# Presummed operands for three ones-products, and a new order of queries and roundings, in a cross-attention and expert kernel

**Trace summary.** The page is one execution under the profiler, slowest core; times in us unless marked ns, Lnnn a source line. Parts: engine busy times, 40 slices in busy tenths (PEclk is TensorE's granted clock), DMA queues, the critical chain, the costliest instruction groups (busy, mean ns, idle before and its releaser), DMA issues.

```text
span 288.8 us, 5488 instructions
## 1 busy us (share of the span) xinstructions
PE 248.4 (86%) x1774; PEld 219.3 (76%) x1776; DVE 219.2 (76%) x625; ACT 182.6 (63%) x463; POOL 173.4 (60%) x210
## 2 busy tenths in 40 slices
PE   7999998879999999999711139999999999999990
PEld 3679897658889899999601026889999999999970
DVE  1456997479899999999677787347898879797641
ACT  2736876444555574675567710786879899999640
POOL 5350442889878888873469927717373837547322
PEclk9999999999999999999955555899999999999997
DMA  7999300000711112122285652303576776823123
GB/s 206 291 313 372 152 2 0 0 0 14 318 39 56 57 36 68 44 75 73 77 313 171 222 204 58 63 1 50 171 199 208 182 281 150 255 47 40 8 28 36
DMA packets 19680, 35.24 MB, mean 122 GB/s; under 512 B 5442, under 2 KB 15042, under 8 KB 17476
## 3 DMA queue, kind: packets, MB, share of 16 engines
q1 hardware_dynamic: 16068, 30.63, 30.8%
q0 software_dynamic: 3584, 4.26, 9.8%
HBM read 28.53 MB, written 6.36 MB: 121 GB/s over the span
## 4 chain that ended last, share of the span: by engine, by line
PE 51%; DVE 22%; POOL 9%; issue 8%; ACT 3%; SPq 3%; DMA 2%; POOLq 1%; DVEq 0%; ACTq 0%
PE bank L723 8%; PE bank L725 5%; PE bank L706 4%; PE bank L707 4%; PE bank L705 4%; DVE hits L985 3%; POOL zq L1409 3%; PE bank L665 3%; DMA tokid<-in_tokid_dram 2%; DVE os L900 2%; POOL root L1400 2%; PE attended L575 2%; SPq L429 2%; PE attended L705 1%; DVE zq L886 1%
## 5 line engine op out<-in xcount | busy, mean ns | idle before, releaser
L1476 POOL DMA_INDIRECT out_dram<-ys,idx x16 | 25.8, 1615 | 39.4 <-DVE ys L1126 37.3
L723 PE MATMUL bank<-w_both,hm_hi 128*128 128x512 f32 x112 | 41.4, 405 | 0.5 <-DVE hm_lo L1099 0.5
L1099 DVE TENSOR_TENSOR hm_lo<-hm,hm_hi 128x512 fp32r<-128x512 f32 x32 | 22.0, 690 | 16.0 <-ACT hm_hi L1318 14.2
L725 PE MATMUL bank<-w_both,hm_lo 128*128 128x256 f32 x128 | 33.3, 280 | 0.0
L1220 ACT ACTIVATE qT<-bank 128x512 f32<-128x512 f32 x16 | 9.6, 598 | 29.0 <-PE bank L566 29.0
L1409 POOL TENSOR_TENSOR zq<-zq,bq 128x512 f32<-128x512 f32 x16 | 24.6, 1538 | 5.1 <-DVE zq L876 5.0
L706 PE MATMUL bank<-xeT_hi,w_hi 128*128 128x256 f32 x96 | 27.2, 283 | 0.0
L705 PE MATMUL bank<-xeT_lo,w_hi 128*128 128x256 f32 x96 | 27.2, 283 | 0.0
L707 PE MATMUL bank<-xeT_hi,w_lo 128*128 128x256 f32 x96 | 27.2, 283 | 0.0
L1454 POOL DMA_INDIRECT xe<-xn_rows,idx x16 | 19.5, 1219 | 10.7 <-DVE idx L1040 5.7
L725 PEld LDWEIGHTS bank<-w_both,hm_lo 128*128 128x128 f32 x128 | 24.2, 189 | 1.1
(11 more groups left out here) (219 smaller groups left out, 848.3 us busy)
## 6 DMA issues: line engine op xcount, KB each, us to landing
w<-in_w1T_dram SPq DMA_DIRECT2D x4, 1024.0 KB, 5.0
w<-in_w2T_dram SPq DMA_DIRECT2D x4, 1024.0 KB, 4.9
w_odd<-in_w1T_dram SPq DMA_DIRECT2D x4, 1024.0 KB, 5.6
w_odd<-in_w2T_dram SPq DMA_DIRECT2D x4, 1024.0 KB, 5.2
w<-in_xT_dram SPq DMA_DIRECT2D x4, 512.0 KB, 9.6
xs<-in_x_dram SPq DMA_DIRECT2D x4, 512.0 KB, 10.2
out_dram<-x SPq DMA_DIRECT2D x16, 128.0 KB, 1.7
xn_rows<-xn SPq DMA_DIRECT2D x16, 128.0 KB, 1.7
```

Of the source, the lines that this page charges most:

```text
L723: pe.matmul(Y[s][:, 0:2 * H], hm_hi[:, f, col], w2_both[:, p, f].rearrange("q s h -> q (s h)"), start=(f == 0), stop=False)
L725: mm = pe.matmul(Y[s][:, H:2 * H], hm_lo[:, f, col], w2_hi[:, p, f, :], start=False, stop=False)
L1099: dve.tensor_tensor(hm_lo[:, 2 * g:2 * g + 2, :], hm[:, 2 * g:2 * g + 2, :], hm_hi[:, 2 * g:2 * g + 2, :].bitcast(F32), ALU.subtract).then ...
L1476: pool.indirect_dma_start(out_rows, bass.IndirectOffsetOnAxis(ap=idx[:, e, s:s + 1].bitcast(U32), axis=0), ys[:, p, s, :], None, compute_o ...
```

**Timings so far.**

| what | value |
|---|---|
| time, median of 3 runs | 290.44 us (290.32 to 290.61) |
| the profiled execution's own time | 290.65 us |
| span of the profiled execution | 288.8 us |
| TensorE busy (matmul) | 248.4 us, 86% |
| VectorE busy | 219.2 us, 76% |
| ScalarE busy | 182.6 us, 63% |
| GpSimd busy | 173.4 us, 60% |
| chain that ended last, by engine | PE 51%, DVE 22%, POOL 9%, issue 8%, ACT 3% |

**Task.**

```python
q = layernorm(x) @ Wq                              # x: (8, 256, 256), Wq: (256, 512)
k, v = split(ctx @ Wkv)                            # ctx: (8, 120, 256)
q = layer_norm(q, ln_q_g, ln_q_b)
k, v = concat([null_k, k]), concat([null_v, v])
q = softmax(q, axis=-1) * 8;  k = softmax(k, axis=keys)
out = (q per head) @ (k^T v per head)
out = layer_norm(out, ln_out_g, ln_out_b) @ Wout   # Wout: (512, 256)
x = x + out
...
# expert layer on layernorm(x): router softmax, each expert takes its 256
# most probable tokens, two dense layers with gelu, results added at the
# tokens, divided by the sum of the gates, and added to x
```

**Change tried.**

- The products with `ones` for the mean of wq, for the bias row and for the mean of wo and rw each become one product of a summed operand. GpSimd makes the sums: wq's two halves; wo times the output bias, added up over its four blocks; the gained wo over its four blocks, and rw's two halves. The sums lie in `os_` and `zq`, which are otherwise used only later. The factor 256 that was in `bow` is now applied when VectorE copies the bias row out.
- TensorE's query mean moves from the end of step 1 to step 2 of the context stage, and the bias row from step 2 to step 3.
- The queries of the first two tiles move from the attention stage to the last step of the context stage: the first ahead of the last turn of the keys, the second ahead of the last product of keys and values.
- VectorE: `bias_operands` is gone; the gain of wo stands in step 2 (was 3), the centring of wq in step 3 (was 2), the means of wq's rows in step 5 (was 3).
- ScalarE: the sums of wq's rows stand in step 4 (was 2), their centring and the rounding of wq in step 5 (were 3 and 4), and the roundings of x for batches 0 to 7 stand in steps 4, 6, 6, 7, 8 and in attention steps 1, 2, 3 (were 3, 4, 5, 6, 7, 8 and attention steps 1, 2); in attention step 3 the rounding of wo goes first.
- GpSimd: the slot table `slotcol` is laid after the sums.

```diff
--- before.py
+++ after.py
@@ -170,7 +170,6 @@
         wv = sba("wv", [P, KH, INNER])
         wq = sba("wq", [P, KH, INNER])
         wo = sba("wo", [P, C, H])
-        bow = sba("bow", [P, C, P])
         gq = sba("gq", [P, INNER])
         bq = sba("bq", [P, INNER])
         wqsum = sba("wqsum", [P, KH])
@@ -234,6 +233,7 @@
         s_last = sem("s_last")
         s_prep = sem("s_prep")
         s_mean = sem("s_mean")
+        s_presum = sem("s_presum")
         s_wqsum = sem("s_wqsum")
         s_wqc = sem("s_wqc")
         s_const = sem("s_const")
@@ -355,11 +355,14 @@
             return ap.rearrange("(a n) -> a n", a=1).to_broadcast([P, n])
 
 
-        PREP_BIAS = 2 + C
-        PREP_QUERIES = PREP_BIAS + KH
-        PREP_MEAN = PREP_QUERIES + 1
-        PREP_GAIN = PREP_MEAN + C + KH
-        PREP_BOUT = PREP_GAIN + 1
+        PREP_GAIN = 2 + C + KH
+        PREP_QUERIES = PREP_GAIN + KH
+        PREP_BOUT = PREP_QUERIES + 1
+        PREP_MEAN = PREP_BOUT + 1
+        SUM_QUERY, SUM_SCALED, SUM_BIAS, SUM_OUTPUT = 1, 2, 4, 7
+        wq_summed = os_[:, 0, :]
+        wo_biased = zq[:].rearrange("q a n -> q (a n)")
+        wo_summed = os_[:, 1, :]
         PREP_DONE = PREP_BOUT + C + KH
         CONST_KV = 6
         ROOT_Q, ROOT_O, ROOT_X = 0, 4, 5
@@ -519,33 +522,14 @@
 
             def query_mean():
                 pe.wait_ge(s_mid, 16 * len(middle))
-                for k in range(KH):
-                    mm = pe.matmul(mean_q[:, 0:INNER], ones, wq[:, k, :], start=(k == 0), stop=(k == KH - 1))
-                mm.then_inc(s_mean, 1)
+                pe.wait_ge(s_presum, SUM_QUERY)
+                pe.matmul(mean_q[:, 0:INNER], ones, wq_summed, start=True, stop=True).then_inc(s_mean, 1)
 
             def bias_row():
-                pe.wait_ge(s_prep, PREP_BIAS)
-                for c in range(C):
-                    mm = pe.matmul(bias_o[:, 0:H], bow[:, c, :], wo[:, c, :], start=(c == 0), stop=(c == C - 1))
-                mm.then_inc(s_mean, 1)
-
-            pe.wait_ge(s_blank, 1)
-            for _ in range(8):
-                pe.matmul(CKV[:, :], blank[:, 0:P], blank[:, :], start=True, stop=True)
-            steps(NB, [(0, keys), (1, k_turn), (0, values), (1, k_times_v)], {1: query_mean, 2: bias_row})
-
-            def output_mean():
-
-                pe.wait_ge(s_prep, PREP_GAIN)
-                pe.wait_ge(s_kexp, NB)
-                for c in range(C):
-                    pe.matmul(mean_o[:, 0:H], ones, wo[:, c, :], start=(c == 0), stop=(c == C - 1))
-                for k in range(KH):
-                    mm = pe.matmul(mean_o[:, H:H + E], ones, rw[:, k, :], start=(k == 0), stop=(k == KH - 1))
-                mm.then_inc(s_mean, 1)
+                pe.wait_ge(s_presum, SUM_BIAS)
+                pe.matmul(bias_o[:, 0:H], ones, wo_biased[:, 0:H], start=True, stop=True).then_inc(s_mean, 1)
 
             Q = bank[4:6]
-            TQ, TO, W, X = bank[6], bank[3], bank[0], bank[7]
 
             def queries(t, p, r):
                 at_least(pe, s_u, t - 1)
@@ -558,6 +542,31 @@
                     pe.matmul(Q[p][:, :], xT_hi[:, r, k, col], wq_hi[:, k, :], start=False, stop=False)
                     mm = pe.matmul(Q[p][:, :], xT_lo[:, r, k, col], wq_hi[:, k, :], start=False, stop=(k == KH - 1))
                 mm.then_inc(s_q, 1)
+
+            def first_queries(b, p, r):
+                if b == NB - 1:
+                    queries(0, 0, 0)
+
+            def second_queries(b, p, r):
+                if b == NB - 1:
+                    queries(1, 1, 0)
+
+            def later_queries(t, p, r):
+                if t >= 2:
+                    queries(t, p, r)
+
+            pe.wait_ge(s_blank, 1)
+            for _ in range(8):
+                pe.matmul(CKV[:, :], blank[:, 0:P], blank[:, :], start=True, stop=True)
+            steps(NB, [(0, keys), (1, first_queries), (1, k_turn), (0, values), (1, second_queries), (1, k_times_v)], {2: query_mean, 3: bias_row})
+
+            def output_mean():
+
+                pe.wait_ge(s_presum, SUM_OUTPUT)
+                pe.wait_ge(s_kexp, NB)
+                pe.matmul(mean_o[:, 0:H + E], ones, wo_summed[:, 0:H + E], start=True, stop=True).then_inc(s_mean, 1)
+
+            TQ, TO, W, X = bank[6], bank[3], bank[0], bank[7]
 
             def q_turn(t, p, r):
                 pe.wait_ge(s_qsub, t + 1)
@@ -622,7 +631,7 @@
 
             pe.wait_ge(s_vs, NB)
             pe.wait_ge(s_keTs, NB)
-            steps(NT, [(5, o_turn), (7, route), (4, attend), (0, queries), (3, q_turn), (6, x1_turn), (5, project)],
+            steps(NT, [(5, o_turn), (7, route), (4, attend), (0, later_queries), (3, q_turn), (6, x1_turn), (5, project)],
                   {1: output_mean})
 
 
@@ -764,12 +773,6 @@
             dve.tensor_scalar(null_less, nullk[:], -1.0, None, ALU.mult).then_inc(s_prep, 1)
             dve.wait_ge(s_prep, 2)
 
-            def bias_operands():
-                dve.wait_ge(s_mid, 16 * len(middle))
-                for c in range(C):
-                    dve.tensor_scalar(bow[:, c, :], ones, bo[:, c:c + 1], float(NX), ALU.mult, ALU.mult)\
-                       .then_inc(s_prep, 1)
-
             def centre_queries():
 
 
@@ -784,7 +787,8 @@
                 dve.tensor_scalar(wqmean[:], wqsum[:], -1.0 / INNER, None, ALU.mult).then_inc(s_prep, 1)
 
             def gain_output():
-                dve.wait_ge(s_mean, 2)
+                dve.wait_ge(s_mid, 16 * len(middle))
+                dve.wait_ge(s_presum, SUM_SCALED)
                 for c in range(C):
                     dve.tensor_scalar(wo[:, c, :], wo[:, c, :], go[:, c:c + 1], None, ALU.mult)\
                        .then_inc(s_prep, 1)
@@ -793,7 +797,8 @@
                        .then_inc(s_prep, 1)
 
             def bias_output():
-                dve.tensor_copy(bout[:], bias_o[:, 0:H]).then_inc(s_prep, 1)
+                dve.wait_ge(s_mean, 2)
+                dve.tensor_scalar(bout[:], bias_o[:, 0:H], float(NX), None, ALU.mult).then_inc(s_prep, 1)
 
             def centre_output():
 
@@ -860,8 +865,7 @@
                     x_stats(b - 4)
 
             steps(NB, [(0, k_max), (1, k_sum), (-1, ctx_split), (0, between), (1, kv_scale)],
-                  {1: bias_operands, 2: centre_queries, 3: lambda: (mean_rows(), gain_output()),
-                   4: bias_output, 7: lambda: x_stats(4)})
+                  {2: gain_output, 3: centre_queries, 4: bias_output, 5: mean_rows, 7: lambda: x_stats(4)})
 
             Q = bank[4:6]
             W, X, TO = bank[0], bank[7], bank[3]
@@ -1203,9 +1207,8 @@
                     act.activation(wv_hi[:, k, :], wv[:, k, :], ACT.Copy).then_inc(s_wvh, 1)
 
             steps(NB, [(1, keT_copy), (0, k_exp), (0, v_copy)],
-                  {0: wv_high, 2: sum_query_rows, 3: lambda: (centre_query_rows(), x_high(0)),
-                   4: lambda: (wq_high(), x_high(1)),
-                   5: lambda: x_high(2), 6: lambda: x_high(3), 7: lambda: x_high(4), 8: lambda: x_high(5)})
+                  {0: wv_high, 4: lambda: (sum_query_rows(), x_high(0)), 5: lambda: (centre_query_rows(), wq_high()),
+                   6: lambda: (x_high(1), x_high(2)), 7: lambda: x_high(3), 8: lambda: x_high(4)})
 
             Q = bank[4:6]
             TQ, TO, X = bank[6], bank[3], bank[7]
@@ -1244,7 +1247,7 @@
                 act.activation(x1T[:], X[:, 0:H], ACT.Copy).then_inc(s_x1Ts, 1)
 
             steps(NT, [(1, q_squares), (8, xn_scale), (5, o_squares), (5, oT_copy), (3, q_exp), (6, x1T_copy)],
-                  {1: lambda: x_high(6), 2: lambda: x_high(7), 3: wo_high})
+                  {1: lambda: x_high(5), 2: lambda: x_high(6), 3: lambda: (wo_high(), x_high(7))})
 
             act.wait_ge(s_sm, 2)
             act.wait_ge(s_x1, NT)
@@ -1359,10 +1362,25 @@
                 pool.tensor_tensor(wv_lo[:, k, :], wv[:, k, :], wv_hi[:, k, :].bitcast(F32), ALU.subtract)\
                     .then_inc(s_wvl, 1)
             pool.wait_ge(s_mid, 16 * len(middle))
+            pool.tensor_tensor(wq_summed, wq[:, 0, :], wq[:, 1, :], ALU.add).then_inc(s_presum, 1)
+            pool.tensor_tensor(wo_biased.rearrange("q (c h) -> q c h", c=C), wo[:],
+                               bo[:].unsqueeze(2).to_broadcast([P, C, H]), ALU.mult).then_inc(s_presum, 1)
+            for half in (2 * H, H):
+                pool.wait_ge(s_presum, SUM_SCALED if half == 2 * H else SUM_SCALED + 1)
+                pool.tensor_tensor(wo_biased[:, 0:half], wo_biased[:, 0:half], wo_biased[:, half:2 * half], ALU.add)\
+                    .then_inc(s_presum, 1)
             for i in range(4):
                 pool.tensor_copy(constb[:, i, :], const[:, i, :]).then_inc(s_const, 1)
             pool.tensor_scalar(minus[:], const[:, 2, :], -0.5, None, ALU.mult).then_inc(s_const, 1)
             pool.tensor_scalar(slots[:, 0:P], slots[:, 0:P], 0.5, None, ALU.add).then_inc(s_const, 1)
+
+            pool.wait_ge(s_prep, PREP_GAIN)
+            gained = wo[:].rearrange("q c h -> q (c h)")
```

(5 more changed lines are left out.)

**After the run.** The kernel now needs 0.92% less time.

| | before | changed |
|---|---|---|
| time, median | 290.44 us (5 runs, 290.32 to 291.53) | 288.04 us (5 runs, 287.62 to 288.51) |
| ratio to before, with its 95% interval | | 0.9908 (0.9887 to 0.9930) |
| the profiled execution's own time | 290.65 us | 287.73 us |
| its span | 288.8 us | 285.9 us |
| TensorE busy | 248.4 us | 244.3 us |

The kernel became 2.4 us faster by the medians (2.0 to 3.3 us by the interval). The forecast was 289.7 us, 0.7 us faster, and its range ended at 288.2 us.

What follows compares the result with a forecast made beforehand. TensorE first, then VectorE and ScalarE, then a chain through GpSimd were taken to set the pace. 2.8 us off, 2.9 back and 0.8 off gave about 0.7 us net: 289.7 us, range 288.2 to 291.3 us.

Steps and rivals of the forecast that it cites:

- Shorter products: Context stage up to batch 4: query mean, bias row and a hidden DMA wait take about 2.8 us off.
- Early queries: Start of the attention stage: first queries before the last transposes bring the first normalisation to about 51.6 us, 0.8 us off.
- The wait for the means: Around batch 5: ScalarE waits for VectorE's means, then centres and rounds before the keT copy; 2.9 us given back.
- The strongest counter-case: Wait spreads to batches 6 and 7, GpSimd's additions hold VectorE in batches 2 to 4: 291.5 us; slower by over 0.2%: 0.21.
- The way to the end: From the attention stage's start on: the GpSimd chain carries the net gain of about 0.7 us through.

Runs made afterwards that it cites:

- second profile: The changed kernel run again unchanged, on the same chip as the summed products alone: ratio 0.9904 (0.9877 to 0.9931), 288.12 us median.

**Why the kernel came out faster than predicted.**

The forecast was a kernel 0.7 us faster; it became 2.4 us faster. Below, the lead is counted from the keys of batch 1, the last products of the context stage ahead of all that was changed, and mostly up to the first normalisation, VectorE's first step on the queries of the attention stage.

**Main cause.** Most of the gain of 2.4 us is TensorE's time in the two short products of the context stage, for the mean of wq and for the bias row. Against the kernel before, the summed products alone made the kernel 1.8 us faster (ratio 0.9939, 0.9913 to 0.9965) and brought the first normalisation 1.94 us nearer. When the changed kernel issued its short products as often as the old ones, so that only TensorE had more to do, it took 2.3 us longer and the ratio was 0.9986 (0.9955 to 1.0018), not to be told from no gain. The early queries added 1.0 to 1.4 us and the new order of the weights' preparation took back 0.8 us: 1.94 + 1.42 - 0.82 = 2.54 us at the first normalisation.

**Shorter products: right, a little high.** The prediction put 2.8 us on them: 1.0 us from the query mean, 1.4 us from the bias row and 0.4 us of a DMA wait. The products gave 0.9 and 1.3 us (1.98 us down to 1.0, 1.9 down to 0.6), the DMA wait of 0.43 us is gone, and the run with repeated products puts 1.9 to 2.3 us on the products themselves. That TensorE paces the stage where they stand was right: before, the chain that ended last runs through TensorE until 27.8 us, behind both products. From there to 44.7 us it runs through VectorE, which has next to no idle time in that stretch; but TensorE has none either until 46.37 us, where it waits 0.31 us, so the two are nearly even there. The lead at the keys of batch 6 is 3.1 us (24.13 against 27.23 us from the keys of batch 1). That it lies near the forecast 2.8 us is in part luck: with the old order of the weights' preparation put back it was 2.2 us (25.01 us), and the other 0.9 us comes from the new order, from which the prediction expected nothing.

**Early queries: right, and a little more.** Forecast at 0.8 us. With them at their old place the changed kernel was 1.0 us slower by the ratio and 1.01 us later at the first normalisation. In the old order of the weights they were worth 1.42 us. What they do is as forecast: they fill TensorE's idle time in the last step (0.31 us for the exponentials and 0.79 us for the last keT copy before), and the squares start sooner; the last kv scaling then becomes what the normalisation waits for.

**The wait for the means: the step that failed.** The prediction took 2.9 us off for it, and it cost 1.7 us: from the keys of batch 6 to those of batch 7 the changed kernel needs 6.22 us (33.49 to 39.71 us), the kernel before 4.50 us (36.89 to 41.39 us). The prediction saw the right wait: ScalarE idles 1.56 us in batch 5, then does 2.5 us of centring and rounding ahead of the keT copy, and TensorE waits 1.45 us. With the means made one step earlier that wait vanished and the first normalisation came 1.4 us sooner still (ratio of the time 0.9855, 0.9814 to 0.9895, against 0.9908). The size was wrong for a reason that was in the trace, and a second thing was left out of the sum:

- The delay was counted in the clock of the old timeline, from the end of the kv scaling of batch 4. There that scaling started 3.2 us after TensorE's product did (39.17 and 36.00 us); in the changed kernel it starts 2.0 us after it (34.59 and 32.59 us). So the means came 4.3 us nearer to the keys of batch 1 (4.6 us in the bare timelines), 3.1 us by the lead and 1.2 us by this, and not the 2.8 us by which the prediction let everything move. These 1.2 us are the difference between 2.9 and 1.7 us.
- The old order had a wait of its own, which the prediction left on neither side of the sum. ScalarE waited 1.9 us for the centred wq in step 2. Before, TensorE was still late by its long products and did not notice. With short products it would: with the old order put back, ScalarE waited 2.35 us, TensorE 0.62 us for the copy of keT, and the keys of batch 6 came 0.88 us later than in the changed kernel.

Why VectorE was less far behind shows in its own lines. Some of its operations last until a GpSimd addition beside them ends. Before, such an addition is the first of these two lines, and the sum of the keys, 0.16 us in other batches, takes 0.97 us and ends at 32.24 us, the addition at 32.21 us:

```profile
30.94 1.27 POOL L1413 TENSOR_TENSOR w_both<-w,w_both 128x512 fp32r<-128x512 f32 x1 [11.80 <-ACT w_both L1195]
...
31.27 0.97 DVE L828 TENSOR_TENSOR ksum<-ksum,kexp 128x4 f32<-128x4 f32 x1
```

In the changed kernel:

```profile
31.64 1.28 POOL L1431 TENSOR_TENSOR w_both<-w,w_both 128x512 fp32r<-128x512 f32 x1 [5.20 <-ACT w_both L1199]
...
31.92 1.03 DVE L833 TENSOR_TENSOR ksum<-ksum,kexp 128x4 f32<-128x4 f32 x1
```

Between the scalings of batch 2 and batch 4 this happens three times before, for 2.0 us in all (0.97 and 0.43 instead of 0.16 us, and a copy of 1.22 instead of 0.27 us), and once in the changed kernel, for 0.9 us (in its second profile it is the copy, 1.17 instead of 0.27 us, and the scaling is 2.1 us behind). That makes 1.2 us and accounts for most of the difference. ScalarE rounds wq later in the new order, so GpSimd makes the rest of wq, 2.5 us, from 37.74 us on and not from 34.04 us, out of VectorE's way. With the old order put back and the products short, VectorE was held 2.6 us there and its scaling of batch 4 was 3.4 us behind. That GpSimd's additions are the cause is read from these lines; no run took them away by themselves.

So the order moved a wait from batch 2 to batch 5 and made it dearer: 0.9 us won and 1.7 us lost, 0.8 us net. By the prediction's own stretches the measured sum is 3.1 us off up to the keys of batch 6 (2.8 forecast), 1.7 us back (2.9), and 1.2 us off from the keys of batch 7 to the first normalisation (0.8), 2.5 us in all where 0.7 us was forecast. The strongest counter-case, that GpSimd's additions would hold VectorE up in batches 2 to 4 and the wait would spread, did not come: VectorE operations were held by the new additions (below), but TensorE did not wait for any, and the wait stayed in batch 5. It was near, though: in the second profile of the changed kernel VectorE has no idle time from 11.6 us until the means at 35.8 us.

**The way to the end: right.** The prediction let what is won at the start of the attention stage go through to the end by the GpSimd chain. 2.84 us at the first normalisation were 2.6 us at tile 8 and 2.7 us at the last logits. What reaches the start of the attention stage reaches the end; in the chain that ended last it passes mostly through GpSimd up to about 77 us. The shorter mean of wo (0.6 instead of 2.4 us with that of rw) added nothing to be seen: TensorE idles 1.36 us for the first normalisation right behind it.

**What stays open.** The ratio of the kernel with the old order (0.9825 to 0.9935) overlaps with that of the changed one (0.9887 to 0.9930), so the 0.8 us rests on the timelines and the medians. So do the 0.5 to 1.0 us between the summed products alone and the whole change. The later place of the slot table was not tried by itself.

**What to carry to other kernels.**

When an order of work is changed, price both orders: the wait that goes and the wait that comes, each at the pace that the rest of the change will set, since a wait that nobody felt while TensorE was late is felt once TensorE is early. A delay behind another engine's queue has to be counted from when that engine will be there in the new order, not from its old timeline, and an operation that is drawn out in the old timeline, as the copy of 1.22 us here, may be short in the new one. And a product with a constant matrix over several blocks can be made one product over their sum: the adding goes to an engine with time to spare, and the engine that sets the pace gets 2 us back. Here that engine was GpSimd, and its additions held single VectorE operations for 0.9 to 1.0 us, so look at what runs beside them.

**What the runs showed of the hardware.**

Some of VectorE's copies and additions between tiles in SBUF last until a GpSimd addition beside them ends. Before, a copy that takes 0.26 us alone took 1.22 us and ended at 37.94 us, just behind the addition at 37.79 us:

```profile
36.52 1.27 POOL L1413 TENSOR_TENSOR w_both<-w,w_both 128x512 fp32r<-128x512 f32 x1
...
36.72 1.22 DVE L853 CAST cT_hi<-cT 128x240 fp32r<-128x240 f32 x1
```

In the changed kernel the new additions do the same to a copy that starts inside them (the row of GpSimd holds two additions):

```profile
17.13 2.11 POOL L1370 TENSOR_TENSOR zq<-zq 128x512 f32<-128x512 f32 x2
...
17.41 1.16 DVE L858 CAST cT_hi<-cT 128x240 fp32r<-128x240 f32 x1
```

Not every VectorE operation is drawn out: with the old order of the weights put back, the statistics of x took their usual 0.74 us at 36.29 us, inside an addition that ran from 36.06 to 37.51 us. The Trainium skill, SBUF — State Buffer, section "SBUF: two separate sides", says that the two engines share a pair of ports as an exclusive lock, held for the whole instruction; the trace agrees, with 1.22 instead of 0.26 us. In the kernel before, TensorE did not wait for it at the time, though VectorE had no idle time behind it either. In the first profile of the changed kernel the held sum of the keys at 31.92 us (1.03 instead of 0.16 us) lies on the chain that ended last, ahead of the means for which ScalarE and TensorE wait. What it would give to keep GpSimd's addition away from it, 0.9 us at most by these two durations, was not tried.

In the first profile of the changed kernel the granted clock fell from 1.00 to 0.75 on the mean of 58 to 60 us and to 0.50 at 60 to 62 us (0.50 is 1.2 of 2.4 GHz), after TensorE had been busy 0.66, 1.46 and 1.16 us of each 2 us from 52 to 58 us:

```profile
58.00:60.00 2.00, 1.54 (x5) 1.24 (x6) 1.90 (x7) 0.14 (x2) 1.52 (x1) 0.75 0.00 0
60.00:62.00 2.00, 2.00 (x9) 1.70 (x8) 0.87 (x3) 0.15 (x1) 1.85 (x4) 0.50 0.00 0
```

(The columns are: stretch, its length, the busy us with the number of instructions of TensorE's matmul, its weight load, VectorE, ScalarE and GpSimd, then granted clock, DMA share and GB/s.) In the second profile of the same kernel the clock stayed at 1.00 there, and both spans are 285.9 us. The chain that ended last runs mostly through GpSimd in that stretch, which fits that the slower TensorE cost nothing to be seen.

The first loads differ from run to run by more than the parts that were to be told apart: the keys of batch 1 started between 9.36 and 11.07 us in the eight profiles. Only the time from there on made 1 us legible in single profiles.
